# Four of thirteen batches of matrix adds moved from the setup into the two hyperbolic passes

## The chip, the cores and the metric

One core of a Trainium2 chip runs the whole program: TensorE (PE, with its weight loads as PEld), VectorE (DVE), ScalarE (ACT), GpSimd (POOL) and SyncE (SP), with 16 DMA engines. The metric is the device time of one execution in microseconds, the median of several. A profile records one further execution.

## The reference

Four graph layers follow one another on 12,500 nodes of 64 features and 200,000 edges, each with a residual and a layer norm behind it. Layer 0 is hyperbolic: two hops, and in each every edge fetches the rows of its head and its tail and the row of its type, does a long chain of Moebius arithmetic, and is summed at its head:

```python
hyper_head = expmap0(head_emb)
hyper_tail = expmap(tail_emb, hyper_head)
hyper_rel = expmap(rel_emb, hyper_head)
res = project(mobius_add(hyper_tail, hyper_rel))
res = logmap(res, hyper_head) + ricci * 1e-07
res = jax.nn.relu(res)
sums = jnp.zeros((n_entities, res.shape[-1]), res.dtype).at[head].add(res)
```

Layer 1 is two rounds of linear messages with a GRU, layers 2 and 3 are two graph convolutions each. In these three an edge only adds up linear functions of node features, so that one matrix of edge counts serves them all.

## The kernel before

The program is written engine by engine, with semaphores set by hand. It has three parts.

**Setup.** The edges are sorted by head into 52 groups of 32 tiles of 128 edges. GpSimd scatters the sorted edge records (L709). Then, group by group, VectorE, TensorE and ScalarE work out the lists of the group: for each edge a place in the matrix of edge counts (`mat_flat`, two halves in DRAM, fp16) and a number to add there. `find_edges(n)` on VectorE writes both to SBUF (`edge_n` at L1896, `edge_to` at L1899) and raises `edges_ready`. GpSimd then adds them to the matrix with indirect DMAs (L724), one for each tile of 128 edges, 1664 in all. Four streams q, each with its own range of groups (`group_of`), are served in turn, tile by tile. A batch is one group of each stream: four groups, 128 adds, 13 batches. Since two adds of one stream could hit one place, each add waits until the one before it in its stream has landed (`added_to[q]`). The lists of a batch lie in one of two buffers, so VectorE waits at L1894 until GpSimd has finished the batch before the last. When all adds have landed, GpSimd joins the meeting of the five engines (`meet`, `prep0`), which ends the setup.

**Two hyperbolic passes** (`run_pass` for m = 0 and 1), each with a short stage behind it in which the sums become the next hop's table. A pass goes through 52 groups with two sets of buffers h. For each group GpSimd gathers 4096 tail rows of 416 bytes with 32 indirect DMAs (L737) into `rows`, after the group's records are there (`loaded`) and VectorE has released that buffer (`rows_free`, L2086). TensorE fetches head and type rows by products with one-hot tiles (L1008) that ScalarE's queue loads (L1287), and ScalarE copies the results (L1294). VectorE does the arithmetic (`messages`, L1940 to L2093, which begins at L1961), and TensorE sums at the heads; VectorE adds these sums (`add_half`, L2112).

**Six dense passes** multiply the count matrix, loaded block by block, with node features on TensorE (L1085). The matrix isn't read before these.

`rows` and the other buffers of a pass take SBUF that the setup used for other things. `flat_x` is a stretch of 6272 words in each partition, of which `head[1]` and `rel[1]` take the first 5472.

Of the kernel before, what the change touches and what calls it, by code (L numbers as in the profile page):

```python
# [20 lines left out]
I32 = mybir.dt.int32  # L21
I16 = mybir.dt.int16
FP16 = mybir.dt.float16
ALU = mybir.AluOpType
# [3 lines left out]
P = 128  # L28
D = 64
N = 12500  # L30
NB = -(-N // P)
# [4 lines left out]
G = 32  # L36
# [5 lines left out]
GROUPS = 52  # L42
# [5 lines left out]
TW = 104  # L48
C_EE, C_NE, C_IN, C_A, C_PP, C_OM, C_IO, C_KC = range(96, TW)
RW = D + 3  # L50
# [24 lines left out]
SLOTS = 56  # L75
STREAMS = 4
BATCHES = GROUPS // STREAMS
assert BATCHES * STREAMS == GROUPS
HEAVY = 2048
assert E // (HEAVY + 1) <= P  # L80
# [3 lines left out]
COLS = (LOW_TO + 1, NB - HIGH_FROM + 1)  # L84
# [50 lines left out]
def build(nc, a, out):  # L135
    ctx = ExitStack()
    with ctx:
# [3 lines left out]
        def sem(name):  # L141
            return ctx.enter_context(nc.semaphore(name))
# [6 lines left out]
        mat_flat = [nc.dram_tensor(f"mat_{v}", (MAT_ROWS[v] * P * NB * P, 1), FP16, kind="Internal").ap() for v in range(2)]  # L149
# [55 lines left out]
        flat_x = x_room[:, :, :].rearrange("p b d -> p (b d)")  # L205
# [150 lines left out]
        for k in range(2):  # L356
# [10 lines left out]
        same_made, counted, heavy_made, heavy_summed, edges_ready = (  # L367
            sem(x) for x in ("same_made", "counted", "heavy_made", "heavy_summed", "edges_ready"))
        far_counted, far_turned = sem("far_counted"), sem("far_turned")
        added_to = [sem(f"added_to_{q}") for q in range(STREAMS)]  # L370
# [29 lines left out]
        def over(v, w):  # L400

            return v.unsqueeze(2).to_broadcast([v.shape[0], v.shape[1], w])

        def meet(eng, k):

            eng.drain().then_inc(arrived, 1)
            eng.wait_ge(arrived, EPB * k)

        def until(eng, s, v):

            if v > 0:
                eng.wait_ge(s, v)
# [18 lines left out]
        for v in [ALONG] * 2 + [AGAINST] * 4:  # L431
            for _ in v.sweeps:
                for _, k0, kn, sources in v.units:
                    transfers = 2 if v is ALONG and k0 + kn > NB else 1
                    unit_ends.append((unit_ends[-RING] if len(unit_ends) >= RING else 0) + 16 * transfers)
# [5 lines left out]
        def group_of(n):  # L441

            return BATCHES * (n % STREAMS) + n // STREAMS

# [22 lines left out]
        far_block = sc[:, 15, :].bitcast(I32)  # L467
        edge_to = [[sc[:, 16 + STREAMS * b + q, :].bitcast(I32) for q in range(STREAMS)] for b in range(2)]
        edge_n = [[sc[:, 24 + STREAMS * b + q, :].bitcast(FP16)[:, 0:G] for q in range(STREAMS)] for b in range(2)]


        @block.sync
# [228 lines left out]
        @block.gpsimd  # L701
        def _(pool):
            pool.wait_ge(filled, GROUPS * 16)
            for i in range(0, GITERS):
                for h in range(2):

                    until(pool, staged, 2 * i + (h + 1))
                    for c in range(HC):
                        pool.indirect_dma_start(  # L709
                            out=payload[:, :], out_offset=bass.IndirectOffsetOnAxis(ap=addr[:, h, c:c + 1], axis=0),  # L710
                            in_=stage[:, h, c, :], in_offset=None,
                            bounds_check=TILES * P - 1, oob_is_err=False).then_inc(sent[h], 16)
            for h in range(2):
                pool.wait_ge(sent[h], GITERS * HC * 16)
            pool.wait_ge(zeroed, ZEROED)

            for i in range(BATCHES):
                for t in range(G):
                    for q in range(STREAMS):
                        if t == 0:  # L720
                            pool.wait_ge(edges_ready, STREAMS * i + q + 1)
                        if i + t:
                            pool.wait_ge(added_to[q], (G * i + t) * 16)
                        pool.indirect_dma_start(  # L724
                            out=mat_flat[q // 2][:, :], out_offset=bass.IndirectOffsetOnAxis(ap=edge_to[i % 2][q][:, t:t + 1], axis=0),
                            in_=edge_n[i % 2][q][:, t:t + 1], in_offset=None, compute_op=ALU.add,
                            bounds_check=COLS[q // 2] * P * NB * P - 1, oob_is_err=False).then_inc(added_to[q], 16)
            for q in range(STREAMS):
                pool.wait_ge(added_to[q], BATCHES * G * 16)
            meet(pool, BN["prep0"])  # L730

            def gather(m, i, h):

                until(pool, loaded[h], 16 * i + ((m + 1) * LOADED + 16))
                until(pool, rows_free, 2 * i + (m * FREE + h + 1))
                for t in range(G):
                    pool.indirect_dma_start(  # L737
                        out=rows[:, h, t, :], out_offset=None, in_=table_hyp[:, :],
                        in_offset=bass.IndirectOffsetOnAxis(ap=pay[:, h, t, 0:1], axis=0)).then_inc(S["gathered", m][h], 16)

            def run_pass(m):
                gather(m, 0, 0)
                gather(m, 0, 1)
                for i in range(0, ITERS - 1):
                    for h in range(2):
                        gather(m, i + 1, h)
                for h in range(2):
                    pool.wait_ge(S["gathered", m][h], ITERS * G * 16)
                meet(pool, BN[f"pass{m}"])

            def run_dense(m):

                pool.wait_ge(x3_stored, 16 * (m - 1))
                far = 1 if m < 4 else 0
                pool.indirect_dma_start(  # L755
                    out=heavy_x3, out_offset=None, in_=table_lin[:, :],
                    in_offset=bass.IndirectOffsetOnAxis(ap=heavy_idx[:, far:far + 1], axis=0)).then_inc(heavy_here, 16)
                pool.wait_ge(heavy_here, 16 * (m - 1))
                meet(pool, BN[f"pass{m}"])

            run_pass(0)
            meet(pool, BN["hop0"])
            run_pass(1)
            meet(pool, BN["hop1"])
            run_dense(2)
            meet(pool, BN["gru0"])
            run_dense(3)
            meet(pool, BN["gru1"])
            for l in range(2):
                run_dense(4 + 2 * l)  # L770
                meet(pool, BN[f"c{l}a"])
                run_dense(5 + 2 * l)
                meet(pool, BN[f"c{l}b"])
# [692 lines left out]
        def _(dve):  # L1466
            V = nc.vector

            def tt(o, x, y_, op, last=True):
                r = V.tensor_tensor(o, x, y_, op)  # L1470
                if last:
                    dve.drain()  # L1472
                return r
# [8 lines left out]
            def stt(o, x, c, y_, o1, o2):  # L1482
                V.scalar_tensor_tensor(out=o, in0=x, scalar=c, in1=y_, op0=o1, op1=o2)
                dve.drain()
# [191 lines left out]
            for part in range(PARTS):  # L1676
                h, cols = part % 2, slice(part * PC, part * PC + PC)
# [74 lines left out]
            for j in range(4):  # L1752
                own = slice(R * j, R * j + R)
# [59 lines left out]
            for v in range(2):  # L1813
                own = slice(HALF_TILE * v + HALF_TILE // 2, HALF_TILE * v + HALF_TILE)
# [63 lines left out]
            def find_edges(n):  # L1878

                h, batch, q = n % 2, n // STREAMS, n % STREAMS  # L1880
                at_, a_, b_ = (v.bitcast(I32) for v in (edge_at[h], edge_a, edge_b))
                if n:
                    dve.wait_ge(heavy_summed, n)
                for k, v in enumerate((srcf[h], dstf[h])):
                    V.tensor_tensor(by_heavy[k], over(v, P), heavy_on[k].unsqueeze(1).to_broadcast([P, G, P]), ALU.is_equal)  # L1885
                dve.drain().then_inc(heavy_made, 1)
                V.reduce_sum(sum_s, by_heavy[0], axis=AX.X)
                V.reduce_sum(sum_d, by_heavy[1], axis=AX.X)
                dve.drain()
                stt(a_, sum_s, FAR, sum_d, ALU.mult, ALU.mult)  # L1890
                tt(at_, at_, a_, ALU.bitwise_or)
                if batch >= 2:
                    dve.wait_ge(added_to[q], G * (batch - 1) * 16)
                dve.wait_ge(counted, n + 1)  # L1894
                told = ps_counts[:, 0:2 * G].rearrange("p (t k) -> p t k", k=2)
                V.tensor_copy(edge_n[batch % 2][q], told[:, :, 0])  # L1896
                V.tensor_scalar(b_, told[:, :, 1], powers[:, 1:2], FAR, ALU.is_gt, ALU.mult)
                dve.drain()
                V.tensor_tensor(edge_to[batch % 2][q], at_, b_, ALU.bitwise_or)  # L1899
                dve.drain().then_inc(edges_ready, 1)  # L1900

            for n in range(GROUPS):
# [4 lines left out]
                if n:  # L1907
                    find_edges(n - 1)
            find_same(GROUPS - 1)
            find_edges(GROUPS - 1)  # L1910

            for k in range(2):
# [511 lines left out]
```

## Time and profile before

| what | us |
|---|---|
| median of 3 runs (18180.87 to 18191.63) | 18185.98 |
| span of the profiled execution | 20836.8 |
| TensorE busy in that span | 11790.5 |
| VectorE busy | 8095.6 |
| GpSimd busy | 7507.8 |
| ScalarE busy | 1892.1 |

The profiled execution took 2650.8 us longer than the median run, 14.6% of it, so its stages can't be taken over into the timed runs without thought. Busy shares of the whole span say little either, since the three parts of the program have different limits; they have to be read by stage. The setup ends at about 6710 us of the span, pass 0 at about 9880, pass 1 at about 13100, with short stages behind each.

### The profile page before, as it was taken

Reading aid. Unit: us, or ns where it says so; the run is one execution under the profiler, and the core shown is the slowest. Engines: PE = TensorE matmul, PEld = TensorE weight load, DVE = VectorE, ACT = ScalarE, POOL = GpSimd, SP = SyncE. Lnnn points to the kernel's source line nnn. Section 1 sums busy time; section 2 is a strip of 40 time slices with the busy share of each in tenths; the row PEclk is TensorE's granted clock in tenths of the full one; section 3 lists DMA queues with packets and bytes.
Section 4 is the critical chain, followed back from the end, with each engine's and each line's share of the span. In section 5 each row is a group of like instructions: output and inputs, shape, how many; then the busy total and the mean of one; then the engine's idle time right before and its main releaser. Section 6 shows DMA issues by size and latency. Waiting matters only on the chain. (4 is left out here: it accounts for less than half of the span.)

```text
span 20836.8 us, 236077 instructions
## 1 busy us (share of the span) xinstructions
PE 11790.5 (57%) x91170; PEld 10316.4 (50%) x91170; DVE 8095.6 (39%) x14652; ACT 1892.1 (9%) x3455; POOL 7507.8 (36%) x6602
## 2 busy tenths in 40 slices
PE   2223226545551455555455555466666697979897
PEld 1111115444440444444444444466666697979787
DVE  5444446445551666666466666300200201010101
ACT  0000001111110111111111111000100100000000
POOL 4455453777777555554455555000000000000000
PEclk6555556665565555555555555699899898989999
DMA  9800005555552344443344444699799696989699
GB/s 356 325 1 1 1 1 150 119 116 122 119 116 54 112 118 117 120 119 103 106 120 119 117 118 120 145 234 241 162 236 240 176 369 243 370 296 367 245 362 316
DMA packets 4230517, 3579.64 MB, mean 172 GB/s; under 512 B 3190028, under 2 KB 3543584, under 8 KB 4135413
## 3 DMA queue, kind: packets, MB, share of 16 engines
q1 hardware_dynamic: 3652213, 3055.65, 47.4%
q0 software_dynamic: 397504, 181.65, 7.1%
q10 hardware_dynamic: 179712, 327.24, 5.0%
q8 instruction: 756, 12.39, 0.2%
q14 instruction: 332, 2.72, 0.0%
HBM read 2223.07 MB, written 682.34 MB: 139 GB/s over the span
## 5 line engine op out<-in xcount | busy, mean ns | idle before, releaser
L737 POOL DMA_INDIRECT room<-table_hyp,pay x3328 | 3373.4, 1014 | 3016.0 <-DVEq L2086 1833.5
L1008 PE MATMUL pair<-room,side 128*128 x6656 | 1583.1, 427 | 3078.1 <-DMA side<-head_turned 2602.3
L1085 PE MATMUL pair<-room,side 128*128 128x192 bf16 x30694 | 2772.0, 251 | 859.4 <-DMA side<-mat 836.9
L1085 PEld LDWEIGHTS pair<-room,side 128*128 128x128 f16 x30694 | 2580.6, 100 | 1013.6 <-DMA side<-mat 637.2
L1085 PE MATMUL pair<-room,onehot 128*128 128x192 bf16 x31058 | 2771.8, 249 | 510.6 <-DMA onehot<-mat 492.3
L1008 PEld LDWEIGHTS pair<-room,side 128*128 128x128 f32 x6656 | 1453.8, 326 | 3191.9 <-issue 3188.7
L724 POOL DMA_INDIRECT mat<-sc x1664 | 2573.4, 1547 | 979.3 <-issue 454.7
L1085 PEld LDWEIGHTS pair<-room,onehot 128*128 128x128 f16 x31058 | 2569.2, 99 | 677.5 <-DMA onehot<-mat 587.2
L2197 DVE TENSOR_REDUCE acc<-pair 128x128 f32<-128x384 f32 (+1 forms) x314 | 145.2, 524 | 5881.1 <-PE pair L1085 5881.1
L755 POOL DMA_INDIRECT sc<-table_lin,heavy_idx x6 | 5.7, 943 | 6726.9 <-DMA table_lin<-room 6726.9
L709 POOL DMA_INDIRECT payload<-room x1600 | 1555.1, 972 | 1598.8 <-DVEq L1646 1123.7
L793 PE MATMUL pair<-onehot,notbefore 125*125 125x490 bf16 x320 | 213.7, 668 | 1070.4 <-DVE room L1632 1070.4
L1045 PEld LDWEIGHTS pair<-xs,onehot 128*128 128x128 f32 x3328 | 717.6, 332 | 159.7 <-issue 159.7
L1045 PE MATMUL pair<-xs,onehot 128*128 128x64 f32 x3328 | 737.0, 423 | 71.2 <-ACT xs L1325 69.2
L1045 PEld LDWEIGHTS pair<-head,onehot 128*128 128x128 f32 x3328 | 717.6, 332 | 109.9 <-issue 109.9
L1045 PE MATMUL pair<-head,onehot 128*128 128x64 f32 x3328 | 737.0, 423 | 21.8 <-ACT head L1325 17.8
L793 PEld LDWEIGHTS pair<-onehot,notbefore 125*125 125x125 bf16 x320 | 57.5, 180 | 1308.5 <-DVE room L1632 1308.5
L1632 DVE TENSOR_TENSOR room<-pair,onehot 125x490 f32<-125x490 f32 x320 | 213.9, 669 | 946.1 <-remote 827.7
L919 PE MATMUL pair<-pay,side 128*128 128x1 f32 x1664 | 356.0, 348 | 350.7 <-issue 350.7
L919 PEld LDWEIGHTS pair<-pay,side 128*128 128x128 f32 x1664 | 351.8, 326 | 372.4 <-issue 372.4
L1372 ACT COPY onehot<-pair 128x512 f32<-128x512 f32 x56 | 34.1, 610 | 5104.0 <-PE pair L1118 2949.0
L1885 DVE TENSOR_TENSOR onehot<-sc,pair 128x4096 bf16<-128x4096 f32 x104 | 455.1, 4417 | 46.3 <-PE pair L946 42.4
(442 smaller groups left out, 14572.0 us busy)
## 6 DMA issues: line engine op xcount, KB each, us to landing
mat<-xs SPq DMA_DIRECT2D x208, 1568.0 KB
onehot<-mat SPq DMA_DIRECT2D x308, 1024.0 KB, 8.0
side<-mat SPq DMA_DIRECT2D x280, 1024.0 KB, 7.9
onehot<-mat SPq DMA_DIRECT2D x264, 896.0 KB, 7.4
side<-mat SPq DMA_DIRECT2D x240, 896.0 KB, 7.4
side<-head_turned ACTq DMA_DIRECT2D x832, 256.0 KB
onehot<-head_hots SPq DMA_DIRECT2D x208, 1024.0 KB
head_turned<-side ACTq DMA_DIRECT2D x416, 256.0 KB
```

Source lines behind the costliest of these rows:

```text
L709: pool.indirect_dma_start(out=payload[:, :], out_offset=bass.IndirectOffsetOnAxis(ap=addr[:, h, c:c + 1], axis=0), in_=stage[:, h, c, :], ...
L724: pool.indirect_dma_start(out=mat_flat[q // 2][:, :], out_offset=bass.IndirectOffsetOnAxis(ap=edge_to[i % 2][q][:, t:t + 1], axis=0), in_= ...
L737: pool.indirect_dma_start(out=rows[:, h, t, :], out_offset=None, in_=table_hyp[:, :], in_offset=bass.IndirectOffsetOnAxis(ap=pay[:, h, t, ...
L793: nc.tensor.matmul(place[0:EP, 0:CH * NB], notbefore[0:EP, 0:EP], hot_c, start=False, stop=False, skip_group_check=True)
L919: last = nc.tensor.matmul(ps_weight[:, bass.ds(b, 1)], hot_half[u][:, j * P:j * P + P], pay[:, h, HG * u + j, 3:4].bitcast(FP32), start=Fa ...
L1008: last = nc.tensor.matmul(ps_heads[q % 2][:, j * TW:j * TW + TW], sel_t[:, q % 2, j * P:j * P + P], flat_tab[:, bass.ds(b * TW, TW)], star ...
L1045: last = nc.tensor.matmul(sums[:, bass.ds(at, D)], onehot[:, h, t, :], head[h][:, t, 0:D], start=False, stop=False, skip_group_check=True)
L1085: last = nc.tensor.matmul(banks[c // 2][:, D3 * (c % 2):D3 * (c % 2) + D3], block_, x3[:, sources[k], :], start=j + k == 0 and c % 2 == 0, ...
L1372: nc.scalar.copy(u[:, 0:4, :], bank[0][:, :].rearrange("p (b c) -> p b c", c=P))
L1632: V.tensor_tensor(picked, bank[1][0:EP, 0:CH * NB].rearrange("p (c b) -> p c b", b=NB), hist[:, h, c * CH:c * CH + CH, :], ALU.mult).then_ ...
L1885: V.tensor_tensor(by_heavy[k], over(v, P), heavy_on[k].unsqueeze(1).to_broadcast([P, G, P]), ALU.is_equal)
L2197: V.reduce_sum(o, v, axis=AX.X)
```

## The change

Batches 2, 5, 8 and 11 (`LATER`) are no longer added in the setup. Their lists go to a place of their own in the spare end of `flat_x`, 16 groups long, where they stay. The other nine batches (`AT_ONCE`) share the two buffers as before, and VectorE waits only for these. In the setup GpSimd adds the nine batches and joins the meeting. In each pass it adds 256 of the 512 tiles left, five or six ahead of each of 50 gather bursts (behind the burst before, and ahead of the burst's own waits), in the same order of streams and with the same wait for the stream's last add. At the end of a pass it waits until the pass's adds have landed.

```diff
--- before.py
+++ after.py
@@ -75,6 +75,10 @@
 SLOTS = 56
 STREAMS = 4
 BATCHES = GROUPS // STREAMS
+LATER = (2, 5, 8, 11)
+AT_ONCE = [b for b in range(BATCHES) if b not in LATER]
+LATE_ADDS = len(LATER) * G * STREAMS
+LATE_GROUPS = GROUPS - 2
 assert BATCHES * STREAMS == GROUPS
 HEAVY = 2048
 assert E // (HEAVY + 1) <= P
@@ -467,6 +471,16 @@
         far_block = sc[:, 15, :].bitcast(I32)
         edge_to = [[sc[:, 16 + STREAMS * b + q, :].bitcast(I32) for q in range(STREAMS)] for b in range(2)]
         edge_n = [[sc[:, 24 + STREAMS * b + q, :].bitcast(FP16)[:, 0:G] for q in range(STREAMS)] for b in range(2)]
+        LATE_F, LATE_W = G * (TW + RW), len(LATER) * STREAMS * G
+        late_to = flat_x.bitcast(I32)[:, LATE_F:LATE_F + LATE_W].rearrange("p (b q t) -> p b q t", q=STREAMS, t=G)
+        late_n = flat_x.bitcast(FP16)[:, 2 * (LATE_F + LATE_W):2 * (LATE_F + LATE_W) + LATE_W].rearrange("p (b q t) -> p b q t", q=STREAMS, t=G)
+
+        def edges_of(batch, q):
+
+            if batch in LATER:
+                return late_to[:, LATER.index(batch), q, :], late_n[:, LATER.index(batch), q, :]
+            k = AT_ONCE.index(batch) % 2
+            return edge_to[k][q], edge_n[k][q]
 
 
         @block.sync
@@ -714,20 +728,30 @@
                 pool.wait_ge(sent[h], GITERS * HC * 16)
             pool.wait_ge(zeroed, ZEROED)
 
-            for i in range(BATCHES):
+            def add_tile(batch, q, t, before_):
+
+                to, n = edges_of(batch, q)
+                if before_:
+                    pool.wait_ge(added_to[q], before_ * 16)
+                pool.indirect_dma_start(
+                    out=mat_flat[q // 2][:, :], out_offset=bass.IndirectOffsetOnAxis(ap=to[:, t:t + 1], axis=0),
+                    in_=n[:, t:t + 1], in_offset=None, compute_op=ALU.add,
+                    bounds_check=COLS[q // 2] * P * NB * P - 1, oob_is_err=False).then_inc(added_to[q], 16)
+
+            for i, batch in enumerate(AT_ONCE):
                 for t in range(G):
                     for q in range(STREAMS):
                         if t == 0:
-                            pool.wait_ge(edges_ready, STREAMS * i + q + 1)
-                        if i + t:
-                            pool.wait_ge(added_to[q], (G * i + t) * 16)
-                        pool.indirect_dma_start(
-                            out=mat_flat[q // 2][:, :], out_offset=bass.IndirectOffsetOnAxis(ap=edge_to[i % 2][q][:, t:t + 1], axis=0),
-                            in_=edge_n[i % 2][q][:, t:t + 1], in_offset=None, compute_op=ALU.add,
-                            bounds_check=COLS[q // 2] * P * NB * P - 1, oob_is_err=False).then_inc(added_to[q], 16)
+                            pool.wait_ge(edges_ready, STREAMS * batch + q + 1)
+                        add_tile(batch, q, t, G * i + t)
             for q in range(STREAMS):
-                pool.wait_ge(added_to[q], BATCHES * G * 16)
+                pool.wait_ge(added_to[q], len(AT_ONCE) * G * 16)
             meet(pool, BN["prep0"])
+
+            def add_late(k):
+
+                i, t, q = k // (G * STREAMS), k // STREAMS % G, k % STREAMS
+                add_tile(LATER[i], q, t, G * (len(AT_ONCE) + i) + t)
 
             def gather(m, i, h):
 
@@ -741,11 +765,17 @@
             def run_pass(m):
                 gather(m, 0, 0)
                 gather(m, 0, 1)
+                own = LATE_ADDS // 2
                 for i in range(0, ITERS - 1):
                     for h in range(2):
+                        g = 2 * i + h
+                        for k in range(own * g // LATE_GROUPS, own * (g + 1) // LATE_GROUPS):
+                            add_late(own * m + k)
                         gather(m, i + 1, h)
                 for h in range(2):
                     pool.wait_ge(S["gathered", m][h], ITERS * G * 16)
+                for q in range(STREAMS):
+                    pool.wait_ge(added_to[q], (len(AT_ONCE) * G + own * (m + 1) // STREAMS) * 16)
                 meet(pool, BN[f"pass{m}"])
 
             def run_dense(m):
@@ -1889,14 +1919,15 @@
                 dve.drain()
                 stt(a_, sum_s, FAR, sum_d, ALU.mult, ALU.mult)
                 tt(at_, at_, a_, ALU.bitwise_or)
-                if batch >= 2:
-                    dve.wait_ge(added_to[q], G * (batch - 1) * 16)
+                to, count = edges_of(batch, q)
+                if batch in AT_ONCE and AT_ONCE.index(batch) >= 2:
+                    dve.wait_ge(added_to[q], G * (AT_ONCE.index(batch) - 1) * 16)
                 dve.wait_ge(counted, n + 1)
                 told = ps_counts[:, 0:2 * G].rearrange("p (t k) -> p t k", k=2)
-                V.tensor_copy(edge_n[batch % 2][q], told[:, :, 0])
+                V.tensor_copy(count, told[:, :, 0])
                 V.tensor_scalar(b_, told[:, :, 1], powers[:, 1:2], FAR, ALU.is_gt, ALU.mult)
                 dve.drain()
-                V.tensor_tensor(edge_to[batch % 2][q], at_, b_, ALU.bitwise_or)
+                V.tensor_tensor(to, at_, b_, ALU.bitwise_or)
                 dve.drain().then_inc(edges_ready, 1)
 
             for n in range(GROUPS):
```

## Rows read from the trace of the kernel before

**Rows 1.** Stages: busy us of each engine (instructions), PEclk, DMA share, GB/s

```profile
3280.00:6712.00 3432.00, 1660.99 (x9443) 1396.02 (x9443) 1627.54 (x1525) 462.78 (x958) 2573.43 (x1664) 0.59 0.49 113
6712.00:9800.00 3088.00, 1572.93 (x6672) 1414.10 (x6673) 1974.06 (x4917) 560.65 (x909) 1672.01 (x1649) 0.51 0.40 118
9900.00:13096.00 3196.00, 1640.40 (x6985) 1470.54 (x6984) 2009.86 (x4992) 583.63 (x949) 1686.07 (x1664) 0.51 0.40 117
13400.00:20836.00 7436.00, 5801.41 (x62981) 5415.99 (x62979) 675.92 (x1185) 204.32 (x502) 4.71 (x5) 0.94 0.95 275
```

**Rows 2.** GpSimd's groups: busy us, mean ns of one, idle before, releasers

```profile
L737 POOL DMA_INDIRECT room<-table_hyp,pay x3328 | 3373.4, 1014 | 3016.0 <-DVEq L2086 1833.5 <-issue 1001.5 <-DVEq L2128 175.6
L724 POOL DMA_INDIRECT mat<-sc x1664 | 2573.4, 1547 | 979.3 <-issue 454.7 <-DMA mat<-sc 264.7 <-DVEq L1900 259.9
```

**Rows 3.** Waits, 3300 to 6700: us in total, times, longest

```profile
DVE sc L1896 <- DMA mat<-sc: 1027.4, 11, 103.3
...
POOL mat L724 <- issue: 453.8, 1452, 4.8
...
POOL mat L724 <- DMA mat<-sc: 264.7, 198, 5.7
```

**Rows 4.** Timeline of VectorE at L1896: start us, us, instruction, idle before

```profile
3282.11 0.19 DVE L1896 CAST sc<-pair 128x32 f16<-128x32 f32 x1
...
3587.53 0.19 DVE L1896 CAST sc<-pair 128x32 f16<-128x32 f32 x1
...
3665.80 0.19 DVE L1896 CAST sc<-pair 128x32 f16<-128x32 f32 x1 [34.80 <-DMA mat<-sc]
...
3921.09 0.19 DVE L1896 CAST sc<-pair 128x32 f16<-128x32 f32 x1 [103.28 <-DMA mat<-sc]
...
6324.05 0.19 DVE L1896 CAST sc<-pair 128x32 f16<-128x32 f32 x1
```

**Rows 5.** Timeline, last add on GpSimd and VectorE's next instruction

```profile
6705.52 1.55 POOL L724 DMA_INDIRECT mat<-sc  x1 [0.30 <-issue]
...
6709.55 0.30 DVE L2129 COPY pair<-iota 128x128 f32<-128x128 f32 x1 [355.94 <-POOLq L406]
```

**Rows 6.** Timeline of GpSimd, one burst of gathers and the next

```profile
8037.58 0.94 POOL L737 DMA_INDIRECT room<-table_hyp,pay  x1 [17.64 <-DVEq L2086]
...
8048.07 2.69 POOL L737 DMA_INDIRECT room<-table_hyp,pay  x1 [0.30 <-issue]
...
8078.58 0.94 POOL L737 DMA_INDIRECT room<-table_hyp,pay  x1 [0.30 <-issue]
8097.35 0.94 POOL L737 DMA_INDIRECT room<-table_hyp,pay  x1 [17.82 <-DVEq L2086]
```

**Rows 7.** Timeline of VectorE, first instruction of groups 0, 1, 2 in pass 0

```profile
6803.22 0.22 DVE L1961 TENSOR_TENSOR sc<-room,head 128x32 f32<-128x32 f32 x1 [85.04 <-ACT head L1294]
...
6845.09 0.22 DVE L1961 TENSOR_TENSOR sc<-room,xs 128x32 f32<-128x32 f32 x1 [0.22 <-issue]
...
6905.10 0.22 DVE L1961 TENSOR_TENSOR sc<-room,head 128x32 f32<-128x32 f32 x1 [0.22 <-issue]
```

**Rows 8.** Timeline of VectorE beside gather bursts

```profile
8012.05 0.22 DVE L2009 TENSOR_TENSOR sc<-sc 128x64 f32<-128x64 f32 x1 [2.39 <-issue]
...
8047.66 2.28 DVE L1965 TENSOR_TENSOR side<-xs,room 128x2048 f32<-128x2048 f32 x1
```

**Rows 9.** VectorE's groups in pass 0, 6720 to 9800 (columns as rows 2)

```profile
L2112 DVE TENSOR_TENSOR acc<-acc,pair 128x1024 f32 x99 | 120.9, 1221 | 8.3 <-issue 4.4
...
L1957 DVE TENSOR_TENSOR sc<-sc 128x32 f32<-128x32 f32 (+2 forms) x350 | 73.6, 210 | 291.7 <-issue 231.2 <-ACT sc L1318 49.1
```

**Rows 10.** GpSimd's DMA queue, 6400 to 6700, then 6800 to 9700

```profile
q0 software_dynamic: 23328, 0.09, 17.1%
...
q0 software_dynamic: 49109, 81.83, 12.9%
```

## The prediction

> **What bounds the kernel now.** I read the busy time by stage first [rows 1]. From 3280 to 6712 us, where the edge lists are made and the matrix counts are added, GpSimd is busy 2573 of 3432 us and no other engine passes half of that stretch. In the two passes VectorE leads (1974 and 2010 us of some 3100), with GpSimd at 1672 and 1686. The dense rest belongs to TensorE and the DMAs. Then I read GpSimd's own groups [rows 2]: 1664 adds of 1547 ns on L724, and 3328 gathers of 1014 ns on L737 with 3016 us of idle time ahead of them, mostly put down to VectorE's release of the row buffers (L2086).
>
> The waits of the add stage [rows 3] show the direction. VectorE waits 1027 us in 11 stops at L1896 for adds to finish; GpSimd waits for VectorE hardly at all. What it loses is 0.30 us between adds and 265 us in 198 waits for the add before in the same stream. So GpSimd sets the pace. The starts of L1896 [rows 4] give both paces. The first eight groups run without a wait: (3587.53 - 3282.11)/7 = 43.6 us a group, 174.5 a batch. After that VectorE is let go only when a batch of adds is done. Batch 0 ends at 3665.80; the last add begins at 6705.52 and takes 1.55 [rows 5], so twelve batches take 6707.07 - 3665.80 = 3041 us, **253.4 us a batch**, 1.98 per add with its waits (1.85 without). At 6709.55 VectorE wakes after 355.94 us of rest [rows 5]: the meeting ahead of pass 0 waits for GpSimd alone.
>
> **The part removed: four batches of adds.** Four batches are worth 4 x 253.4 = 1014 us, but the lists become the next bound. With the lists of the four batches kept elsewhere, VectorE never waits: nine batches share the two buffers, and the third user (batch 3, lists at about 3805 us) needs batch 0, done at 3666. At 43.6 us a group, group n is listed at 3282 + 43.6n, and the last, n = 51, at 5506. GpSimd ends batches 0 and 1 at 3666 and 3920. Batch 3 can start in full only with n = 15, at 3936, so it loses 16 us; batches 6, 9 and 12 lose as much in the same way, since three batches of lists take 523 us and two of adds 507. The last ends at 3666 + 8 x 253.4 + 4 x 16.5 = 5760. **The meeting comes 6707 - 5760 = 947 us earlier.** What would be late next is VectorE's tail behind the last list: in the trace it ran from 6324.05 [rows 4] with 30 us of work, so it would end near 5536, covered by the last batch's 253 us. If the lists went at 46 us instead, the last would come at 5628 and the saving would fall to about 826: each us on a group costs 51 us.
>
> **The part added: 512 adds in the passes.** Each pass takes 256, 5.12 ahead of each of 50 gather bursts, behind the burst before and ahead of the wait for the row buffer. A gather's queue on GpSimd is thus what lies behind the adds, and VectorE is who waits for it. Cost of one group: 5.12 x 1.85 = 9.5 us, or 5.12 x 1.98 = 10.1 with the stage's waits. In the profiled execution a burst runs from 8037.58 to the end of the gather at 8078.58, 41.9 us with its issue gap, and the next begins at 8097.35 after 17.82 us of waiting [rows 6]. So a group is 59.8 us, GpSimd's need becomes 51.4 to 52.0, and 7.7 us of its rest remain: **in the profiled execution the passes lose nothing**, and it would read 20836.8 - 947 = 19890. The DMA side is small: in the add stage the GpSimd queue fills 17.1% of 16 engines with an add each 1.85 us, so an add is 0.171 x 16 x 1.85 = 5.1 engine-us, five of them 1.6 us on each engine, beside 12.9% for that queue in pass 0 [rows 10].
>
> **But the timed runs aren't the profiled one.** They take 18186 us, 2650.8 less. Where can that lie? The dense rest is 7436 us with TensorE busy for 5801 [rows 1], so at most 1635 lies there, and at least 1016 elsewhere. The passes have a candidate. VectorE's groups show stops with no releaser inside the second half of the gather bursts (2.39 us ahead of L2009) [rows 8], 231 us in one pass on L1957 alone [rows 9]. Group 0, with no burst beside it, takes 6845.09 - 6803.22 = 41.9 us; the next, with one, 60.0 [rows 7]. Adding the two sums of 1.22 us that group 0 doesn't have [rows 9], a group without stops needs 44.3 us. So stops make 15.5 us of a group, 104 x 15.5 = 1612 us in all. I take them to be at least partly the recording's own.
>
> So the timed group is bounded. If dense gives all of its 1635, 1016/104 = 9.8 us go from a group: 59.8 - 9.8 = 50.0. If dense gives half, more is left than the stops hold, and the group is 44.3. At either end GpSimd's 51.4 to 52.0 is now more than the group, and it becomes the bound of the passes. The cost is (51.4 - 50.0) x 100 = 140 us to (52.0 - 44.3) x 100 = 770. Neither end is nearer to a row that I can read in a timed run, so I take the middle, **455 us**. Sum: 18186 - 947 + 455 = **17694 us**, own range 17379 to 18009.
>
> One more thing can stretch an add there. The ninth gather of the burst, at 8048.07, took 2.69 us while VectorE's L1965 ran from 8047.66 for 2.28 us [rows 6, 8]: the gather seems held until that operation ended. The Trainium skill ("SBUF — State Buffer", Who interferes with whom) states that a VectorE operation with two SBUF inputs holds the port that GpSimd reads through, for the whole instruction; the trace agrees, 2.69 against 0.94. By it up to 2.69 - 0.94 = 1.75 us of a group's adds could be lost, an estimate of 175 us more, and the sum would be 17869.
>
> **The rivals.**
> *A: the rest is real.* If the stops in VectorE's groups belong to timed runs too, GpSimd rests 17.8 us a group there as well, and the adds hide whole: 18186 - 947 = 17239. For it: the trace's plain reading [rows 2, 6]. Against: the 1016 us that dense can't give.
> *C: an add is cheaper untimed, so there was less to save.* If the 0.30 gap and the waits belong to the recording, a batch is 128 x 1.55 = 198 us. Before, the adds would end at 3415 + 13 x 198 = 5989 (group 3 is listed three groups of 43.6 after 3282 [rows 4]); after, at 5506 + 198 = 5704, held by the lists: 285 saved. GpSimd's group would be 41.9 + 5.12 x 1.55 = 49.8, 2.6 over the middle group of 47.2, 260 given back: 18161, no change.
> *D: slower, by the wait for the stream's add.* The fifth add of a group must wait until the first, four adds earlier, has landed; ahead of it in the queue stand the burst's gathers. Every gather behind it waits too. The longest such wait in the add stage is 5.7 us [rows 3]. On top of the 44.3 us group: 770 + 570 - 947 = 393 lost, 18579. It decides once the adds cost a group over 9.5 us, so with GpSimd 7.7 over, from a wait of 1.8 us. Against it: only 198 of 1664 adds waited at all, 1.3 us in the mean.
> *That it doesn't do what it says:* the adds stay 1664 in number, and if the meeting doesn't come earlier, the lists were the bound; the 1027 us of VectorE's waits speak against that.
>
> **How the numbers follow.** The forecast (GpSimd bounds the passes, part given back) 0.56; A 0.22; C 0.09; D 0.13. Faster by over 0.2% (36 us, about what a measurement of this kernel can tell from no change) are the forecast and A, 0.78; same is C with a little of the forecast's upper end, 0.09; slower is D, 0.13. The forecast and A hold 0.78, so the range runs from A to C, 17230 to 18160, and leaves out D.
>
> **What would show it.** L724 at 1152 in the add stage, the waits at L1896 gone, the meeting near 5760 (right) or near 6700 (the first part is wrong). In the passes 5 or 6 adds behind each burst, and the wait ahead of the burst at about 8 us in place of 17.8; a group over 61 us in the profile, or waits of several us ahead of a fifth add, would speak for D. A profile that is 947 us shorter while the timed runs gain half of that is the forecast; if both gain 947, A is right and my reading of the stops is wrong. A timed gain near nothing with the meeting 940 us earlier in the profile would be C.

## The result, and the profile after

The changed kernel takes 17929.37 us, the median of 4 runs (17918.8 to 17935.51), against 18183.42 of the kernel before (4 runs); the ratio is 0.986, with a 95% interval of 0.9846 to 0.9874. That is 254 us less, 1.4%. The forecast was 17694.

The recording of the changed kernel was no longer than its timed runs, so its stages can be read as they are:

```profile
span 17933.4 us, 236049 instructions
```

To have the same for the kernel before, it was recorded once more (the run e1_before_again below), and this time its span, too, was that of the timed runs:

```profile
span 18156.8 us, 236077 instructions
```

The two together are the comparison that the first recording couldn't give. Stages of the kernel before, in that second recording (end of the sort, adds, pass 0 with the short stage behind it, pass 1, the rest; the columns are those of [rows 1]):

```profile
1000.00:2244.00 1244.00, 506.25 (x2181) 253.36 (x2181) 858.74 (x875) 22.60 (x47) 880.34 (x906) 0.56 0.07 16
2244.00:5671.00 3427.00, 1652.10 (x9437) 1389.77 (x9437) 1625.07 (x1521) 462.87 (x958) 2573.35 (x1664) 0.59 0.48 113
5671.00:8146.00 2475.00, 1666.05 (x7158) 1504.12 (x7158) 2075.91 (x5143) 586.27 (x975) 1690.58 (x1664) 0.52 0.49 151
8146.00:10464.00 2318.00, 1564.91 (x6720) 1416.89 (x6720) 2000.15 (x4992) 553.24 (x922) 1690.97 (x1664) 0.52 0.51 159
10464.00:18156.00 7692.00, 5937.37 (x63800) 5546.33 (x63800) 812.47 (x1365) 230.21 (x537) 5.65 (x6) 0.92 0.94 270
```

And of the changed kernel:

```profile
1000.00:2249.00 1249.00, 519.68 (x2184) 257.57 (x2184) 859.61 (x877) 22.62 (x47) 884.56 (x907) 0.53 0.07 16
2249.00:4731.00 2482.00, 1632.43 (x9436) 1381.54 (x9436) 1626.16 (x1520) 463.55 (x958) 1782.62 (x1152) 0.64 0.61 155
4731.00:7553.00 2822.00, 1665.69 (x7158) 1506.50 (x7158) 2074.21 (x5144) 586.41 (x975) 2085.07 (x1920) 0.52 0.48 133
7553.00:10227.00 2674.00, 1577.78 (x6773) 1431.39 (x6774) 2007.31 (x5000) 557.79 (x926) 2087.43 (x1920) 0.52 0.49 138
10227.00:17933.00 7706.00, 5899.30 (x63749) 5513.04 (x63748) 801.94 (x1356) 226.00 (x532) 5.67 (x6) 0.93 0.93 269
```

The add stage went from 3427 us to 2482, 945 us less. Pass 0 with its short stage grew from 2475 to 2822, pass 1 from 2318 to 2674: 703 us given back in these two recordings (686 by the medians, below). The sort and the dense rest stay, within 5 and 14 us. VectorE's first instruction of pass 0 [rows 5] marks the meeting:

```profile
4731.73 0.29 DVE L2160 COPY pair<-iota 128x128 f32<-128x128 f32 x1 [237.39 <-POOLq L410]
```

GpSimd's groups answer to [rows 2]; first the undisturbed recording of the kernel before, then the changed kernel, where the adds of the setup (from `sc`) and those of the passes (from `xs`, the spare end of `flat_x`) stand apart:

```profile
L737 POOL DMA_INDIRECT room<-table_hyp,pay x3328 | 3381.6, 1016 | 1412.5 <-issue 989.0 <-DVEq L2086 258.3 <-DVEq L2128 160.1
L724 POOL DMA_INDIRECT mat<-sc x1664 | 2573.3, 1546 | 939.6 <-issue 451.0 <-DMA mat<-sc 268.8 <-DVEq L1900 219.8
```

```profile
L761 POOL DMA_INDIRECT room<-table_hyp,pay x3328 | 3233.8, 972 | 1170.0 <-issue 1013.6 <-DVEq L2159 149.1 <-DMA pay<-payload 6.7
L736 POOL DMA_INDIRECT mat<-sc x1152 | 1782.6, 1547 | 784.0 <-issue 298.7 <-DMA mat<-sc 268.3 <-DVEq L1931 217.0
...
L736 POOL DMA_INDIRECT mat<-xs x512 | 938.7, 1833 | 156.1 <-issue 148.1 <-DMA mat<-xs 7.9
```

In the kernel before GpSimd waited 258 us for VectorE's release of a row buffer, in the whole of both passes. In the changed kernel that wait is gone: what is left ahead of the gathers is the 0.30 us of issue and one stop of 149 us between the passes. GpSimd has become the bound. The waits of 5500 to 7400 us, inside pass 0, show it from the other side:

```profile
DVE sc L1992 <- DMA room<-table_hyp,pay: 261.3, 36, 9.8
...
POOL mat L736 <- DMA mat<-xs: 3.0, 10, 0.3
```

VectorE now waits for gathered rows at the head of its groups (L1992 is L1961 of before), and the late adds hardly wait for the add before in their stream. One group of the changed kernel on GpSimd, from the last gather of a burst to the third of the next, answers to [rows 6]:

```profile
6000.88 0.95 POOL L761 DMA_INDIRECT room<-table_hyp,pay  x1 [0.30 <-issue]
6002.13 1.61 POOL L736 DMA_INDIRECT mat<-xs  x1 [0.30 <-issue]
6004.05 1.58 POOL L736 DMA_INDIRECT mat<-xs  x1 [0.30 <-issue]
6005.93 3.65 POOL L736 DMA_INDIRECT mat<-xs  x1 [0.30 <-issue]
6009.89 1.55 POOL L736 DMA_INDIRECT mat<-xs  x1 [0.30 <-issue]
6011.74 1.55 POOL L736 DMA_INDIRECT mat<-xs  x1 [0.30 <-issue]
6013.59 1.01 POOL L761 DMA_INDIRECT room<-table_hyp,pay  x1 [0.30 <-issue]
6014.90 0.98 POOL L761 DMA_INDIRECT room<-table_hyp,pay  x1 [0.30 <-issue]
6016.19 0.95 POOL L761 DMA_INDIRECT room<-table_hyp,pay  x1 [0.31 <-issue]
```

Five adds stand between two bursts, with no wait but the issue gap. From 5540.9 to 6992.4 us VectorE begins 28 groups: 51.84 us each.

### The profile page after: what moved, and what is told of

It reads as the page before. It is cut to its first block and busy times, and to the rows that moved or that the text cites. A ratio compares the mean times of both kernels' runs of the same rounds, so it can differ in the third digit from the quotient of the medians.

```text
span 17933.4 us, 236049 instructions
## 1 busy us (share of the span) xinstructions
PE 11697.9 (65%) x91170; PEld 10290.0 (57%) x91170; DVE 8108.6 (45%) x14652; ACT 1865.3 (10%) x3455; POOL 7522.0 (42%) x6602
## 5 line engine op out<-in xcount | busy, mean ns | idle before, releaser
L761 POOL DMA_INDIRECT room<-table_hyp,pay x3328 | 3233.8, 972 | 1170.0 <-issue 1013.6
L736 POOL DMA_INDIRECT mat<-sc x1152 | 1782.6, 1547 | 784.0 <-issue 298.7
L736 POOL DMA_INDIRECT mat<-xs x512 | 938.7, 1833 | 156.1 <-issue 148.1
```

Source lines behind the costliest of these rows:

```text
L736: pool.indirect_dma_start(out=mat_flat[q // 2][:, :], out_offset=bass.IndirectOffsetOnAxis(ap=to[:, t:t + 1], axis=0), in_=n[:, t:t + 1], ...
L761: pool.indirect_dma_start(out=rows[:, h, t, :], out_offset=None, in_=table_hyp[:, :], in_offset=bass.IndirectOffsetOnAxis(ap=pay[:, h, t, ...
```

## The experiments

**The kernel before, recorded again.** There is no edit.

> The kernel before, recorded once more, to see its stages where the recording is not longer than the timed runs. Theory (GpSimd has become the bound of the passes, and the 690 us that the change gave back lie there): the passes of before stand at about 45 us a group, (51.84 - 691/100), with VectorE the one that has no rest and GpSimd waiting about 3 to 4 us ahead of a burst; the add stage takes 3423 us, as in the first recording. Rival (the stops beside the bursts are the kernel's own): 59.8 us a group in a recording that is again near 18186 us long.

Measured: a span of 18156.8 us. VectorE begins 32 groups from 6026.4 to 7461.5, 44.85 us each. A burst, its slow gather and the next burst on GpSimd:

```profile
6690.18 0.94 POOL L737 DMA_INDIRECT room<-table_hyp,pay  x1 [2.64 <-DVEq L2086]
...
6700.68 2.68 POOL L737 DMA_INDIRECT room<-table_hyp,pay  x1 [0.30 <-issue]
...
6734.80 0.94 POOL L737 DMA_INDIRECT room<-table_hyp,pay  x1 [2.64 <-DVEq L2086]
```

The period is 6734.80 - 6690.18 = 44.62 us, of which GpSimd waits 2.64, a little under the 3 to 4 expected. VectorE's groups have no stops beside the bursts: in pass 0 its waits at L1957 without a releaser, 231 us in [rows 9], come to 1.5 us (5680 to 8140 us). The theory holds, and the stops were the first recording's. They were not all of it. The first add came at 3283.7 us there and at 2245.7 here, so of the 2680 us between the two spans 1038 lay in the stages ahead of the adds; the passes, from VectorE's first instruction at 6709.55 to the last gather at 13095.5, took 6386 us against 10461.9 - 5671.3 = 4791 here, which is 1595 more. The dense rest behind them gave 46 (7741 us against 7695).

**No late adds.**

```diff
-                        for k in range(own * g // LATE_GROUPS, own * (g + 1) // LATE_GROUPS):
-                            add_late(own * m + k)
```

The wait for the landing of these adds at the end of a pass goes with them.

> The changed kernel without the 512 late adds: four batches are left out of the matrix, and the passes do no adds. Theory: the setup's gain alone remains, 18183 - 946 = 17237 us, and the passes are back at the pace of before, about 45 us a group; the adds in the passes cost 17929 - 17237 = 692 us, 1.35 us each. Rival (something else in the change holds the passes up, such as the place of the lists or a later start of the loads): over 17400 us.

Measured: 17217.69 us against 18155.22 of before, ratio 0.9484 (0.9468 to 0.9499): 937.5 less. GpSimd's gathers are back at the times of before, wait and all:

```profile
L761 POOL DMA_INDIRECT room<-table_hyp,pay x3328 | 3382.7, 1016 | 1414.5 <-issue 988.6 <-DVEq L2113 259.1 <-DVEq L2155 159.9
```

So all that the change gives back, but for a few us, comes from the 512 adds in the passes, and not from where the lists lie.

**Two batches in place of four.**

```diff
-LATER = (2, 5, 8, 11)
+LATER = (4, 8)
```

> The change with two batches, 4 and 8, kept for the passes in place of four: 2.56 adds ahead of a burst. Theory (a batch moved saves 237 us of setup, and in the passes costs nothing until GpSimd has no rest left, then 128 x 2.13 = 273 us): the setup ends 474 us earlier than before, GpSimd needs 40.9 + 2.56 x 2.13 = 46.4 us of a group against 44.9, 150 us are given back, and the time is about 17860 us, 70 below the change with four. Rival (each add costs the same in the passes, 1.35 us, whatever their number): 18183 - 474 + 346 = 18055 us.

Measured: 17968.24 us, ratio 0.9896 (0.988 to 0.9913): 187 less than before, so less is won than with four. Neither figure was met. The meeting came 465 us earlier (5206.0 against 5671.3), as the theory had it, but 278 us were given back, not 150. The theory had GpSimd's time in the passes too low, and the gathers show it:

```profile
L761 POOL DMA_INDIRECT room<-table_hyp,pay x3328 | 3343.0, 1005 | 1171.9 <-issue 1013.0 <-DVEq L2159 148.9 <-DMA pay<-payload 9.3
...
L736 POOL DMA_INDIRECT mat<-xs x256 | 495.3, 1935 | 78.0 <-issue 78.0
```

A gather takes 1005 ns here and 972 with four batches. I had taken GpSimd's need without adds from the changed kernel's gathers, and thus its rest as 4 us a group; in the kernel before they take 1016 ns, and the rest is the 2.64 us that the trace shows.

**One batch.**

```diff
-LATER = (2, 5, 8, 11)
+LATER = (6,)
```

> The change with one batch, 6, in place of four: 1.28 adds ahead of a burst. Theory (the adds stay on GpSimd and cost about 1.85 us wherever they stand; all that is won is the rest that GpSimd had in the passes, 258 us in the undisturbed recording of before, 2.6 us a group): 128 x 1.85 = 237 us of adds fit into that rest, so one batch wins nearly all that four do, 18155 - 234 + 0 to 30 = 17921 to 17951 us. Rival (each add in the passes costs 1.13 to 1.37 us whatever their number, as the runs with two and four batches divide out): 18155 - 234 + 145 to 175 = 18066 to 18096 us.

Measured: 17990.72 us against 18161.59, ratio 0.9903 (0.9887 to 0.992): 171 less. The meeting came 217 us earlier (5454.0), and 46 us were given back. The rival's cost of 145 to 175 is out; the theory's end of 30 is missed by 16, by gathers again slower:

```profile
L761 POOL DMA_INDIRECT room<-table_hyp,pay x3328 | 3423.9, 1029 | 1174.1 <-issue 1013.6 <-DVEq L2159 149.1 <-DMA pay<-payload 10.7
...
L736 POOL DMA_INDIRECT mat<-xs x128 | 229.3, 1791 | 39.0 <-issue 39.0
```

**The sum over GpSimd.** With these runs the passes can be reckoned: GpSimd's busy time there (gathers and late adds), plus 0.30 us for each add, less the 3381.6 us of before, less the 258 us of rest. Beside it stands what was given back: the meeting's gain less the run's. The meeting is taken at VectorE's first instruction of pass 0, which is the first of the two starts of this line in the undisturbed recording of before, and came at 4728.4 and 4730.3 us in the last two kernels of the table:

```profile
L2129 DVE COPY pair<-iota x2: 295/295/295, 5671.3 to 8146.8; 128x128 f32<-128x128 f32 x2
```


| late adds | by GpSimd's time | given back |
|---|---|---|
| 512, the change | 4172.5 + 154 - 3381.6 - 258 = 687 | 940 - 254 = 686 |
| 256 | 3838.3 + 77 - 3381.6 - 258 = 276 | 465 - 187 = 278 |
| 128 | 3653.2 + 38 - 3381.6 - 258 = 52 | 217 - 171 = 46 |
| 512, spread (below) | 4244.0 + 154 - 3381.6 - 258 = 758 | 943 - 179 = 764 |
| 512, one input from PSUM (below) | 4066.2 + 154 - 3381.6 - 258 = 581 | 941 - 362 = 579 |

The two columns agree within 8 us. What is given back is GpSimd's added time less its rest. With four batches that added time is 945/512 = 1.85 us an add, what an add takes alone; with two batches 2.08, with one 2.42, since VectorE holds GpSimd up longer there. An undisturbed gather takes 945 ns and an undisturbed add 1547. Above these, the passes of before lose 237 us on GpSimd and those of the change 235, but those with two batches lose 297 and those with one batch 310. The 60 and 73 us more are what brings 1.85 us an add up to 2.08 and 2.42. The traces show much of where they lie: in both kernels some 40 gathers meet a product of VectorE (128 x 1024, both inputs in SBUF) that no gather of before meets. One of them with one batch, on GpSimd and then on VectorE:

```profile
5681.96 1.96 POOL L761 DMA_INDIRECT room<-table_hyp,pay  x1 [0.30 <-issue]
```

```profile
5681.89 1.21 DVE L2001 TENSOR_TENSOR side<-room,side 128x1024 f32<-128x1024 f32 x1
```

The run without a second SBUF input, below, tests such a meeting for another product; for this one it is read from the traces alone.

**The adds spread among the gathers of the burst.**

```diff
                 for t in range(G):
+                    for k in late[len(late) * t // G:len(late) * (t + 1) // G]:
+                        add_late(k)
                     pool.indirect_dma_start(
```

> The change, with the five or six adds of a group spread evenly among the 32 gathers of its burst instead of standing ahead of them. Theory (issue time alone counts; the product that holds up an add now holds up a gather or an add): 17900 us, within 40 us. Rival (the place behind the burst costs in itself, because the burst's last gathers and the adds crowd the DMA queue, or the fifth add waits for the first): over 60 us less.

Measured: 17982.64 us, ratio 0.9902 (0.9885 to 0.9918). That is 179 less than before, 75 short of the change: slower, which neither theory had.

```profile
L763 POOL DMA_INDIRECT room<-table_hyp,pay x3328 | 3413.6, 1026 | 1169.2 <-issue 1006.2 <-DVEq L2159 148.8 <-DVEq L2117 7.0
...
L736 POOL DMA_INDIRECT mat<-xs x512 | 830.4, 1622 | 156.0 <-issue 156.0
```

The long adds are gone (1622 ns in the mean against 1833), but the gathers went from 972 to 1026 ns, and GpSimd is busy 4244.0 us where the change has 4172.5. Part of these 71.5 us can be read in the rows of the changed kernel's group above: the first add behind a gather takes 1.61 us, the second 1.58, then 1.55; the first gather behind an add 1.01, then 0.98, then 0.95. Spread out, nearly every add pays for a change of kind twice. In this run an add takes 1.61 us and the two gathers behind it 0.98 and 0.95 to 0.96, so that an add brings about 0.1 us of this, 51 us in all, against 0.18 us a burst and 18 in the change: an estimate of 33 us, less than half of the loss. The slow gather of 2.6 us is back as well, since VectorE's product now meets a gather: 100 gathers take over 2 us here and 4 in the change, where 95 adds do. Held up by that product, a gather here loses 1.67 us in the mean, an add of the change 1.35.

**One input of VectorE's product from PSUM.** The product is zero then, and the hyperbolic sums lack that term.

```diff
-                TT(prod, hd[:, :, 0:D], t_[:, :, 0:D], MUL)
+                TT(prod, hd[:, :, 0:D], ps_iota[:, 0:1].unsqueeze(1).to_broadcast([P, G, D]), MUL)
```

> The change, with one input of VectorE's product of 128 x 2048 at the head of each group (2.28 us, both inputs in SBUF) read from PSUM instead; the product is zero then, and the hyperbolic sums aren't the reference's. Theory (the port rule: GpSimd's indirect DMA waits until a VectorE operation with two SBUF inputs has ended): the one add of a group that takes 3.25 to 3.65 us takes 1.55, GpSimd's group is some 2 us shorter, 18155 - 254 - 200 = about 17700 us. Rival (the long add waits for the DMA rings or for the stream): no change, 17900 us.

In the changed kernel the long add of the group above begins at 6005.93 and takes 3.65 us; on VectorE there stands

```profile
6005.39 0.22 DVE L1992 TENSOR_TENSOR sc<-room,head 128x32 f32<-128x32 f32 x1 [5.63 <-DMA room<-table_hyp,pay]
...
6005.88 2.28 DVE L1996 TENSOR_TENSOR side<-head,room 128x2048 f32<-128x2048 f32 x1
```

a product of 2.28 us with both inputs in SBUF, to 6008.16. Measured without the second SBUF input: 17799.86 us, ratio 0.9801 (0.9785 to 0.9818), 362 less than before and 108 less than the change. The rival (no change) is out. The size was half of what was expected. The long adds of the change, 101 over 1.7 us, take together 136 us more than 1547 ns each, not 200, and some are left:

```profile
L761 POOL DMA_INDIRECT room<-table_hyp,pay x3328 | 3240.1, 974 | 1169.3 <-issue 1013.0 <-DVEq L2159 149.0 <-DMA pay<-payload 6.7
...
L736 POOL DMA_INDIRECT mat<-xs x512 | 826.1, 1613 | 157.2 <-issue 152.4 <-DMA mat<-xs 4.8
```

The mean add fell from 1833 to 1613 ns, 113 us over the 512, and the gathers stayed. Of the adds 26 still take over 1.7 us, up to 2.58. By the trace nearly all of them meet the next product with both inputs in SBUF:

```profile
5784.53 2.56 POOL L736 DMA_INDIRECT mat<-xs  x1 [0.30 <-issue]
```

```profile
5784.45 1.23 DVE L2000 TENSOR_TENSOR side<-head,side 128x1024 f32<-128x1024 f32 x1
```

**Adds where GpSimd rests.** Four batches, but 24 adds behind the last burst of each pass and 44 between the meeting that ends pass 0 and the next.

```diff
+                add_some(END)
                 for h in range(2):
                     pool.wait_ge(S["gathered", m][h], ITERS * G * 16)
...
                 meet(pool, BN[f"pass{m}"])
+                if not m:
+                    add_some(HOP)
```

The wait for the adds' landing is left only at the end of pass 1.

> The change with its four batches, but 92 of the 512 late adds moved out of the loop of groups to where GpSimd rests: 24 behind the last burst of each pass, 44 in the short stage between the passes (of 149 us of rest there). Theory (GpSimd's issue time is what the passes wait for, so an add where GpSimd rests is free): 92 x 2.13 = 196 us less than the change, about 17735 us. Rival (the adds cost by the DMA traffic they bring, or by their landing): no more than 50 us less.

Measured: **17757.37 us**, ratio 0.9778 (0.9761 to 0.9794), 398 less than before and 144 more than the change won. The rival's bound of 50 is passed. The 196 expected reckoned an add at 2.13 us, the mean with its collisions; at 1.85, 92 adds come to 170. Most of the 26 us that are missing is GpSimd's busy time, which grew by 20 us (4192.4 against 4172.5). Of the stop of 149 us between the passes 4.5 us are left ahead of the gathers and 11 ahead of an add:

```profile
L761 POOL DMA_INDIRECT room<-table_hyp,pay x3328 | 3226.3, 969 | 1024.6 <-issue 1013.0 <-DMA pay<-payload 6.7 <-DVEq L2169 4.5
...
L736 POOL DMA_INDIRECT mat<-xs x512 | 966.1, 1887 | 166.7 <-issue 155.1 <-DVEq L410 11.0 <-DMA mat<-xs 0.6
```

**Three batches with the gaps.** `LATER = (3, 6, 9)` in the kernel of the last run.

> Three batches (3, 6, 9) and the 92 adds in the two gaps, so that 292 stay ahead of the bursts. Theory (only GpSimd's rest counts, and the gaps use the same rest as with four): the same time as four batches with the gaps, 17757 us, within 40 us. If fewer adds in the loop are better in themselves (273 us for a batch there against 237 in the setup): about 17690 us.

Measured: 17792.66 us against 18161.59, ratio 0.9794 (0.9777 to 0.981): 369 less, where four batches had 398. The 29 us lie within the theory's 40, and 17690 is out.

```profile
L761 POOL DMA_INDIRECT room<-table_hyp,pay x3328 | 3319.2, 997 | 1026.1 <-issue 1013.3 <-DMA pay<-payload 7.9 <-DVEq L2169 4.5
...
L736 POOL DMA_INDIRECT mat<-xs x384 | 726.8, 1893 | 127.8 <-issue 115.5 <-DVEq L410 11.0 <-DMA mat<-xs 1.2
```

Fewer adds stand in the loop, and each gather takes 997 ns in place of 969. Four batches with the gaps are, by this small margin, the fastest of the runs that compute everything, faster than both kernels of the case.

## Why the prediction was right in direction and too high in its gain

**The part removed** was right in sum: the meeting came 5671.3 - 4731.7 = 940 us earlier, 947 forecast. The lists were covered as forecast, VectorE resting 237 us at the meeting, and its waits at L1927 (L1896 of before) are gone. That the sum came so near is partly luck. The 4 x 16.5 us for which GpSimd was to wait for lists did not occur: from 2300 to 4700 us it waits for VectorE only in the first batch. In their place a batch took 261 us and not 253.4. The waits for the add before in the stream, of which the forecast let four of thirteen parts go, stayed whole (268.3 us ahead of 1152 adds, 268.8 ahead of 1664); so an add moved saved its own 1.85 us, 512 x 1.85 = 947, and not 1.98. Why these waits stayed was not tried.

**GpSimd's need in a pass** was right: 51.84 us a group against 51.4 to 52.0. Its parts moved: 32 gathers take 40.7 us there and not 41.9, and an add 2.13 with its gap and not 1.85 to 1.98, since VectorE's product now holds up an add and no longer a gather.

**The timed group was mis-sized**, and this is the step that failed. Bounded by 44.3 and 50.0, it was taken in the middle at 47.2 us; it is 44.85. So 686 us were given back, not 455. The lower bound, worked out from group 0 and two sums, was near the truth, and the upper one rested on a wrong list of places: the dense rest was allowed to give up to 1635 us and gave 46, and the stages ahead of the adds weren't on the list, though 1038 us lay there.

**The stops** beside the bursts were the recording's, as I took them to be in part; they were so nearly whole: of the 15.5 us that they were reckoned at, a group lost 59.8 - 44.85 = 14.95.

**The port** by the Trainium skill ("SBUF — State Buffer", Who interferes with whom): the trace agrees that GpSimd's instruction waits for the end of a two-input operation of VectorE (3.65 us against 1.55), and the run with one input from PSUM bears it out. The estimate of 175 us more did not come, because the same operation held up a gather before: over 945 ns a gather and 1547 an add, 237 us were lost in the passes of before and 235 in those of the changed kernel.

**The rivals.** A fell, as the rest of 17.8 us wasn't there. C fell: an undisturbed add stage has the same 1547 ns and 0.30 us gaps. D fell at its wait: 7.9 us in all ahead of the 512 late adds. What D said of a group of 44.3 us, 770 us back, was near.

## What to carry to other kernels

Work moved to another stage of the same engine won here only the rest which that engine has there: 258 us, which the adds of one batch of four nearly fill, and the other three batches cost in the passes about what they save in the setup. The place of the moved work among the engine's own also changes how long another engine holds it up: where VectorE's work was left as it is, from 2 us less than before to 73 us more. A rest between the passes is worth more than a place inside a loop that is within 3 us of being bound by that engine. Before an idle time is spent, the span of the recording should be held against the timed runs, and where the two differ the idle times should be taken from another recording.

## What was not expected of the hardware

One recording of the same kernel was 2651 us longer than the timed runs, another agreed with them. The surplus lay in the stages ahead of the adds (1038 us) and in the passes (1595 us), with 46 in the dense rest and none in the add stage, 3423 us in both. Why was not tried.

On GpSimd an indirect DMA that follows one of the other kind takes some 0.06 us longer (1.61 against 1.55, 1.01 against 0.95), and the next one 0.03. Behind a single add, in the run with the adds spread, the gather takes 0.98. That is part of what the adds lost when they were spread, and gathers held up by VectorE's products are behind the rest.
